# Fill rows of the key stacks sent as 32-row transfers, and three products of zeros ahead of every second product of the first maxima

### What is the reference?

```python
inner = (x @ Wi).reshape(Bb, Tt, Hh, dh).transpose(0, 2, 1, 3)   # B=4, T=512, H=16, dh=8
outer = (x @ Wo).reshape(Bb, Tt, Hh, dh).transpose(0, 2, 1, 3)
alignment = jnp.einsum('bhqd,bhkd->bhqk', inner, outer) / scale
attn_align = jax.nn.softmax(alignment, axis=-1)
attn = attn_align * aperture.transpose(0, 2, 1)[..., :, None] * expression.transpose(0, 2, 1)[..., None, :]
attn = attn / (attn.sum(axis=-1, keepdims=True) + 1e-08)
converged = jnp.einsum('bhqk,bhkd->bhqd', attn, v)
```

### What was edited?

Before, each of the two tiles got one transfer of the row of ones (16 KB) and one of 31 rows of zeros, all 31 read from one row in DRAM. Now a block of 32 rows (31 of zeros, one of ones, 512 KB) is written to DRAM at the start of the kernel, and each tile gets one transfer of 32 rows from it, at the same place in the program as before. In `first_maxima`, ahead of every even unit, TensorE runs three 128x128 by 128x512 products of zeros in 16-bit floats into the bank that the unit then overwrites, after the wait for that bank: 48 products in all.

```diff
-        zero_row_dram = nc.dram_tensor("zero_row_dram", [1, G * PAIRS * S], F32, kind="Internal").ap()
+        k_rows_dram = nc.dram_tensor("k_rows_dram", [TILE - ROWS, G * PAIRS * S], F32, kind="Internal").ap()
...
+        KEEP_BUSY = 3
...
+            sp.wait_ge(consts_made, 7)
+            quarter_rows = k_rows_dram.rearrange("r (q n t) -> (r q) n t", q=4, t=S // 2)
+            sp.dma_start(quarter_rows, zeros[:].bitcast(F32).unsqueeze(1).broadcast_to([P, 4, S // 2])).then_inc(k_rows_stored, 16)
+            sp.wait_ge(k_rows_stored, 16)
+            sp.wait_ge(ones_row_made, 1)
+            sp.dma_start(k_rows_dram[TILE - ROWS - 1:TILE - ROWS].rearrange("r (a t) -> r a t", t=64),
+                         ones_row[:].unsqueeze(1).broadcast_to([1, G * PAIRS * S // 64, 64])).then_inc(k_rows_stored, 16)
...
-            sp.wait_ge(consts_made, 7)
-            zero_floats = zeros[0:2 * G * PAIRS].bitcast(F32)
-            sp.dma_start(zero_row_dram.rearrange("a (p t) -> (a p) t", t=S // 2), zero_floats).then_inc(zero_row_stored, 16)
-            sp.wait_ge(zero_row_stored, 16)
-            sp.wait_ge(ones_row_made, 1)
+            sp.wait_ge(k_rows_stored, 32)
             sp.wait_ge(gate_up_done[0], 2 * MI * E)
             for jj in range(2):
-                at = TILE * jj + MAX_ROW
-                sp.dma_start(k_stack[at:at + 1].bitcast(F32).rearrange("r g pp (a t) -> r (g pp a) t", t=64),
-                             ones_row[:].unsqueeze(1).broadcast_to([1, G * PAIRS * S // 64, 64])).then_inc(k_rows_filled, 16)
-                sp.dma_start(k_stack[TILE * jj + ROWS:at].bitcast(F32).rearrange("r g pp t -> r (g pp t)"),
-                             zero_row_dram.broadcast_to([MAX_ROW - ROWS, G * PAIRS * S])).then_inc(k_rows_filled, 16)
+                sp.dma_start(k_stack[TILE * jj + ROWS:TILE * jj + TILE].bitcast(F32).rearrange("r g pp t -> r (g pp t)"),
+                             k_rows_dram).then_inc(k_rows_filled, 16)
             store_parts(0)
...
             def first_maxima(n, units):
                 pe.wait_ge(stacks_loaded[n], STACK_DMAS)
                 for u in units:
+                    if u % 2 == 0:
+                        pe.wait_ge(max_taken, ring_wait(n, n, u, 3))
+                        for _ in range(KEEP_BUSY):
+                            nc.tensor.matmul(ps[:, ring_bank(n, u), :], zeros[:, 0:P], zeros[:], start=True, stop=True)
                     max_scores(n, n, u)
...
             pe.wait_ge(xnT_ready[1], B)
-            pe.wait_ge(k_rows_filled, 64)
+            pe.wait_ge(k_rows_filled, 32)
```

More of the change, by code:

```diff
@@ L186, in macaron_block @@
         attention_consts = sem("attention_consts")
-        ones_row_made, zero_row_stored, k_rows_filled = sem("ones_row_made"), sem("zero_row_stored"), sem("k_rows_filled")
+        ones_row_made, k_rows_stored, k_rows_filled = sem("ones_row_made"), sem("k_rows_stored"), sem("k_rows_filled")
         x_loaded = [sem(f"x_loaded{b}") for b in range(B)]
```

### What does the profiler show before the change?

The page is one execution under the profiler, slowest core; times in us unless marked ns, Lnnn a source line. Parts: engine busy times, 40 slices in busy tenths (PEclk is TensorE's granted clock), DMA queues, the critical chain, the costliest instruction groups (busy, mean ns, idle before and its releaser), DMA issues.

```text
span 519.7 us, 7791 instructions
## 1 busy us (share of the span) xinstructions
PE 413.0 (79%) x2252; PEld 221.5 (43%) x2252; DVE 388.7 (75%) x841; ACT 236.6 (46%) x439; POOL 54.3 (10%) x103
## 2 busy tenths in 40 slices
PE   2605999997912899999999999999996506999995
PEld 2501557774501344333333333333443402557773
DVE  6698859897803887888888888888655598768884
ACT  2400443333301116777777777777775201543332
POOL 5510001120000001000000000000002510011100
PEclk9999999999675657999999999999999655999999
DMA  6000001210405480111111111110010000011212
GB/s 164 1 0 1 1 30 62 61 34 28 178 26 194 139 325 27 43 53 45 42 41 41 41 41 41 41 41 1 7 58 0 0 0 2 1 33 58 62 30 81
DMA packets 24935, 26.96 MB, mean 52 GB/s; under 512 B 3778, under 2 KB 16594, under 8 KB 24850
## 3 DMA queue, kind: packets, MB, share of 16 engines
q1 hardware_dynamic: 24912, 26.67, 16.2%
HBM read 17.05 MB, written 9.45 MB: 51 GB/s over the span
## 4 chain that ended last, share of the span: by engine, by line
PE 58%; DVE 21%; issue 11%; DMA 6%; ACT 2%; POOL 1%; SPq 0%; DVEq 0%; POOLq 0%; ACTq 0%
PE ps L1160 12%; PE ps L1134 11%; DVE neg_max L808 8%; PE ps L1150 5%; PE ps L1036 5%; DMA parts_dram<-part_lo 5%; DVE probs L746 4%; PE ps L1019 3%; PE ps L1051 3%; PE ps L1021 2%; PE ps L1020 2%; PE ps L1052 2%; PE ps L961 2%; PE ps L1169 2%; PE ps L1142 2%
## 5 line engine op out<-in xcount | busy, mean ns | idle before, releaser
L808 DVE TENSOR_REDUCE neg_max<-ps 128x1 f32<-128x512 f32 x256 | 163.4, 685 | 36.5 <-PE ps L1134 34.8
L597 ACT ACTIVATE probs<-ps 128x512 f32<-128x512 f32 x256 | 137.1, 592 | 57.4 <-PE ps L1150 56.2
L1134 PE MATMUL ps<-stacks 63*128 63x512 f32 x256 | 88.7, 522 | 27.1 <-DMA stacks<-parts_dram 20.3
L1134 PEld LDWEIGHTS ps<-stacks 63*128 63x128 f32 x256 | 35.5, 197 | 104.1 <-DVE neg_max L808 74.8
L1150 PE MATMUL ps<-stacks 64*128 64x512 f32 x256 | 70.5, 419 | 0.5 <-ACT probs L597 0.5
L1160 PE MATMUL ps<-probs,v_ext 128*32 128x512 f32 x512 | 69.0, 612 | 0.0
L523 ACT CAST stacks<-ps 128x512 fp32r<-128x512 f32 x32 | 17.2, 589 | 67.5 <-PE ps L1000 67.5
L1150 PEld LDWEIGHTS ps<-stacks 64*128 64x128 f32 x256 | 34.1, 191 | 13.4 <-ACT probs L597 10.4
L769 DVE TENSOR_TENSOR vae_and_gates<-heads_out,ps 128x512 f32<-128x512 f32 x32 | 21.9, 687 | 20.6 <-ACT heads_out L531 18.4
L746 DVE TENSOR_TENSOR probs<-slot_row,slot 128x1024 f16<-128x1024 f16 x32 | 36.5, 1221 | 0.1
L451 POOL TENSOR_TENSOR w_lo<-w_gu,w_hi 128x512 fp32r<-128x512 f32 x16 | 20.5, 1288 | 149.7 <-ACT w_hi L510 149.7
(11 more groups left out here) (150 smaller groups left out, 560.2 us busy)
## 6 DMA issues: line engine op xcount, KB each, us to landing
stacks<-parts_dram SPq DMA_DIRECT2D x64, 128.0 KB, 2.4
parts_dram<-part_hi SPq DMA_DIRECT2D x8, 512.0 KB, 4.6
parts_dram<-part_lo SPq DMA_DIRECT2D x8, 512.0 KB, 5.5
w_gu<-in_L_ffn_Wg_dram SPq DMA_DIRECT2D x16, 128.0 KB, 2.1
w_gu<-in_L_ffn_Wu_dram SPq DMA_DIRECT2D x16, 128.0 KB, 2.2
wd_sb<-in_L_ffn_Wd_dram SPq DMA_DIRECT2D x16, 128.0 KB, 2.3
x<-in_L_attn_x_dram SPq DMA_DIRECT2D x4, 256.0 KB, 3.8
out_dram<-x SPq DMA_DIRECT2D x4, 256.0 KB, 2.9
```

Source lines behind the costliest of these rows:

```text
L597: nc.scalar.activation(probs[:, u // HG, u % HG, :], ps[:, RING + ring_bank(step, u), :], ACT.Exp, scale=SCORE_SCALE).then_inc(probs_ready, 1)
L808: nc.vector.tensor_reduce(neg_max[:, g, qt, col:col + 1], ps[:, ring_bank(step, u), :], AX.X, ALU.max, negate=True).then_inc(max_taken, 1)
L1134: nc.tensor.matmul(ps[:, ring_bank(step, u), :], q_stack[rows, g, pp, chunk(qt)], k_stack[rows, g, pp, :], start=True, stop=True).then_inc ...
```

### What were the times without the change?

| what | value |
|---|---|
| profiled execution, device time | 521.46 us |
| its span | 519.7 us |
| mean granted TensorE clock | 0.91 |
| PE busy | 413.0 us (79%) |
| DVE busy | 388.7 us (75%) |
| ACT busy | 236.6 us (46%) |
| chain: PE, DVE, issue, DMA | 58%, 21%, 11%, 6% |
| chain: DMA parts_dram<-part_lo | 5% |
| parts_dram<-part_lo, x8, 512.0 KB each, issue to landing | 5.5 us (median) |
| stacks<-parts_dram, x64, 128.0 KB each, issue to landing | 2.4 us (median) |

### Faster or slower?

New time over old: 0.9595, so faster.

The changed kernel takes 501.04 us (median of 4 runs, 500.68 to 501.31) against 522.15 us before (median of 4, 521.08 to 523.35): ratio 0.9595, 95% interval 0.957 to 0.9619, 21.1 us less. The profiled spans are 519.7 us before and 499.0 us after.

The account below looks back on a forecast made before the run. The prediction took a transfer to set the end between the first expert layer and the attention. 522.8 - 18.6 (stalled store) - 4.5 (clock) = 499.7 us; it predicted 499 us, range 493 to 507.

Parts of the forecast that it names:

- the prediction's 38: Two fills of 31 rows, 496 KB each, issued just ahead of the stalled store: about 38 us needed at 26 GB/s.
- What is removed from the chain: Last store of the first batch's low parts, before the attention: landing in 5.5 us instead of 24.14 saves 18.6 us.
- The clock after the wait: Maxima and projections after TensorE's 20.34 us wait: now waiting only some 2 us, it works on with the clock still high.
- The step that failed: First maxima: two maximum products and three of zeros take about 1.15 us, under VectorE's 1.22, so zeros are hidden.
- the prediction's second term: Clock from projections to first attention products: gains 1.25, about 1.7, 1 and about 2, less some 1.5: about 4.5 us net.
- The way to slower that the prediction named: Fills do not delay the store, zeros run at half clock: 16 pairs add 27 us, 550 us; chance of slower 0.02.

### Why was the prediction right in time and direction, and where it missed?

**The main cause.** The kernel is 21.1 us faster because the constant rows of the key stacks are sent in transfers of 32 rows and no longer of 31. With this part of the change alone, without the products of zeros, it took 499.1 us against 522.4: 23.3 us less. Before, two transfers of 496 KB moved 26 to 29 GB/s at a DMA share of 0.06 to 0.07, one engine of 16, from 116 us on; at 26 GB/s their 992 KB take 39 us (the prediction's 38 counts a KB as 1000 bytes). A store issued at 136.9 us behind them took 24.14 us to land, and TensorE stood idle for 20.34 us, between 145 and 155 us every other engine too. With the same 31 rows sent from 31 distinct rows in DRAM the wait was again 24.81 us and the kernel took 526.0 us; with 32 rows all read from one DRAM row it took 501.9 us. So it is the number of rows, not the repeated reading of one row; 31 and 32 are the only counts that were run. The Trainium skill says in "DMA: Bandwidth & Descriptors", section "Queues, rings and completion order", that each engine consumes its descriptors in ring order; by that the later store, spread over all engines, ends only when the busy one has come to its share. The trace agrees: the four stores ahead of the loads, issued 0.6 to 2.2 us apart, landed 1.25 or 1.26 us apart, and a sixteenth of a store, 32 KB, takes 1.26 us at 26 GB/s. As an estimate, 992 KB of fills and 128 KB of the four stores take one engine 44 us at 26 GB/s and 40 at 29, from 115.6 us to between 155 and 160; the last store landed at 161.0.

**What is removed from the chain: 18.6 us predicted, 20.4 measured.** The prediction took the stalled store's 24.14 us less the median landing of such stores, 5.5, and left TensorE a wait of some 2 us. With the fills changed alone the first maximum came 1.18 us after the start of the projection ahead of it, against 21.59 us. The term was too small because the median was the wrong figure for this store: it now lands in 3.6 us, 1.9 less, and the loads behind it end while TensorE is still projecting, so that it does not wait at all. The new writes to DRAM at the start cost nothing that the traces show, as predicted.

**The clock after the wait: right, but put down to the wrong part.** The prediction said that TensorE, no longer idle, would start the maxima at full clock. It did (granted clock 1.00 from 140 to 176 us), and the last query and key projection took 1.91 us instead of 3.66. But the kernel with the fills alone starts them at 1.00 too: 2.2 us of gain in the first step need no zeros. Nor was the clock at half throughout before: after the wait it rose at about 170 us and fell again at about 173, so that the stretch at 170 to 175 us had 0.83.

**The step that failed: the zeros are not hidden, and give next to nothing.** Ahead of every second maximum TensorE ran three products of zeros, to keep its clock up. The prediction compared 5 products of 0.23 us, 1.15 us a pair, with VectorE's 1.22 and called the zeros hidden. This is a comparison of throughputs, and the ring of three banks has a latency: the zeros start only when VectorE has released the bank, and the product that VectorE needs next stands behind them. Measured, four maxima take 1.29 us of VectorE + 0.05 + 0.82 of zeros + 0.47 of products = 2.63 us, 1.31 a pair, against 2.4 for four without zeros. With the sets ahead of the very first products, three zeros cost 2.66 us in the first step (14.95 us from the projection to the transposes, against 12.29 without), where 1.5 was predicted, and gave back 0.93 in the second. Nothing came back in the attention that follows: VectorE is then busy with a reciprocal, and TensorE waits for the maximum behind it (timelines of DVE and PE, and one stretch, of the changed kernel):

```profile
171.81 1.75 DVE L866 RECIPROCAL expression<-vae_and_gates 128x256 f32<-128x256 f32 x1
174.49 0.50 PE L1136 MATMUL ps<-stacks 63*128 63x512 f32 x1 [1.72 <-DVE neg_max L810]
170.00:175.00 5.00, 2.82 (x15) 1.22 (x13) 4.93 (x9) 2.73 (x5) 0.78 (x3) 1.00 0.72 267
```

TensorE is busy 2.82 of these 5 us, and the clock falls at about 176.6 us, so the first eight value products take 1.94 us as before (1.93), where the prediction counted about 2 us of gain for that stretch. That the wait brings the clock down is read from the order of events; no run took it away. In sum the prediction's second term, 4.5 us net for the clock, is 2.2 us from the fills less 1.7 for the zeros. Timed, the kernel without zeros takes 499.1 us, with one 501.8, with two 499.7, with three 501.0, and the intervals of the ratios to the kernel before overlap; that three zeros cost more than they give rests on the traces. The zeros alone on the old fills give 525.9 us against 522.4.

**The number.** 499 us was predicted (its sum gave 499.7) with 493 to 507, and 501.04 measured. The small error is in part luck, as two larger ones offset each other: 1.8 us too little for the stall and about 4 us too much for the clock. The way to slower that the prediction named, zeros at half clock without the stall gone, would have cost less than its 27 us: with the old fills the clock rose nearly 9 us after the first zeros, and they cost 3.4 us.

### What carries over to other kernels?

Look at the DMA share in stretches where nothing else runs: 0.06 at about 26 GB/s is one engine of 16, and the cure may be in a transfer issued long before the one that waits, here one row more in it. Work put in to hold TensorE's clock costs time where it stands between an engine's release and the next product it needs (another place for it was not tried); compare the loop's latency, not the busy shares, and time the kernel without it. Split a change of two parts before praising either: here one brought more than the whole gain and the other took 2 us back.

### What did the runs show of the hardware that was not expected?

- Keeping TensorE busier is not better step by step: with one product of zeros for every two maxima the clock fell from 1.00 at about 153.7 us, 1 us later than with none, and the zeros then ran at half clock; the kernel took 501.8 us, against 499.1 with none and 499.7 with two. With two and three the clock stood at 1.00 through both steps of maxima and fell after TensorE's next long wait for VectorE (1.72 us), at about 172 and 177 us. The Trainium skill, "TensorE: Matmul & The Clock Gate", Part 1, puts it so: "the default state is throttled, and activity releases the throttle"; the trace of the kernel before agrees, as the clock stood at 0.50 at 150 to 155 us, with every engine idle, and came back to 1.00 at about 170 us, after 5 us of work.
- A single DMA engine moved 26 to 29 GB/s here from DRAM to rows of 16 KB (29 at 118 to 130 us, 26 at 142 to 160 us). The Trainium skill, "DMA: Bandwidth & Descriptors", section "Specifications", gives about 27 GiB/s, which is 29 GB/s; the traces show that or a little less.
- Two fills of 512 KB on all engines move 203 to 210 GB/s averaged over 115 to 120 us, at a share of 0.89 to 0.95, while stores and loads of stacks at the same share or more show 338 to 381 GB/s. Why the fills run at a lower rate for their share stays open.
